# Cross-attention on one core: two neighbouring scores wait for their banks together, ahead of the first

### What does this kernel compute?

```python
qn = layer_norm(q, q_norm_g, q_norm_b)
kvn = layer_norm(kv, kv_norm_g, kv_norm_b)
Q = (qn @ Wq).reshape(B, N_q, NUM_HEADS, D_HEAD).transpose(0, 2, 1, 3)
K = (kvn @ Wk).reshape(B, N_kv, NUM_HEADS, D_HEAD).transpose(0, 2, 1, 3)
V = (kvn @ Wv).reshape(B, N_kv, NUM_HEADS, D_HEAD).transpose(0, 2, 1, 3)
scores = jnp.einsum('bhqd,bhkd->bhqk', Q, K) / jnp.sqrt(jnp.float32(D_HEAD))
attn = jax.nn.softmax(scores, axis=-1)
ctx = jnp.einsum('bhqk,bhkd->bhqd', attn, V).transpose(0, 2, 1, 3).reshape(B, N_q, D_ATTN)
out = q + jax.nn.gelu(ctx @ Wo + bo, approximate=False)
```

### What was edited?

Places of a step's sequence are paired: an even place with the odd one behind it. If the other score of the pair is one that is computed in this step, the even place makes both waits, first that of the odd place's bank and then its own, and the odd place makes none. Where the other score isn't computed (at the two ends of the whole run), a place makes its own wait. What each wait asks for, the banks and the order of all work stay as they are.

```diff
         def score_bank(eng, b, s, kind, i):
-            back = bank_before(PER_STEP * s + SCORE_AT[(s, kind, i)], PER_STEP * NU, NSCORE)
+            at = SCORE_AT[(s, kind, i)]
+            if valid(b if SCORES[s][at ^ 1][0] == "st" else unit(b, s, 1)[0]):
+                if at % 2 == 0:
+                    bank_free(eng, b, s, at + 1)
+                    bank_free(eng, b, s, at)
+            else:
+                bank_free(eng, b, s, at)
+            return score_at(s, kind, i)
+
+        def bank_free(eng, b, s, at):
+            back = bank_before(PER_STEP * s + at, PER_STEP * NU, NSCORE)
             while back > -2 * PER_STEP * NU:
...
                     wait(eng, exp_done if kind2 == "st" else max_done, 16 * (NU * b3 + u3) + i2 + 1)
                     break
                 back = bank_before(back, PER_STEP * NU, NSCORE)
-            return score_at(s, kind, i)
```

### Where does the old version spend its time?

How to read it: one execution, slowest core, us unless ns; L and a number is a source line. 1 busy time by engine, 2 the same in 40 slices (tenths; PEclk the granted TensorE clock), 3 DMA queues, 4 the chain that set the end, 5 groups by cost and what they waited for, 6 DMA issues and landing times.

```text
span 3252.7 us, 49985 instructions
## 1 busy us (share of the span) xinstructions
PE 3221.7 (99%) x16611; PEld 2124.3 (65%) x16611; DVE 2255.8 (69%) x4769; ACT 2281.0 (70%) x3985; POOL 2315.2 (71%) x1544
## 2 busy tenths in 40 slices
PE   8999999999999999999999999999999999999998
PEld 5566666666666666666666666666666666666664
DVE  6677667676676676666766766766667767667664
ACT  5677666777767777667767667776777676677765
POOL 3677776777677777777776677777777766777765
PEclk9999999999999999999999999999999999999999
DMA  4534444444445344443444454444434444544432
GB/s 152 123 95 117 127 113 121 106 119 120 114 114 135 102 117 125 110 125 102 123 117 117 114 126 112 117 120 110 130 97 125 118 119 114 124 114 115 120 87 78
DMA packets 193009, 376.84 MB, mean 116 GB/s; under 512 B 22625, under 2 KB 22641, under 8 KB 188658
## 3 DMA queue, kind: packets, MB, share of 16 engines
q1 hardware_dynamic: 192288, 372.86, 44.1%
q10 hardware_dynamic: 466, 0.80, 0.1%
HBM read 138.42 MB, written 33.82 MB: 53 GB/s over the span
## 4 chain that ended last, share of the span: by engine, by line
PE 97%; DVE 1%; ACT 1%; issue 1%; POOL 0%; DMA 0%; ACTq 0%; POOLq 0%; DVEq 0%
PE gen L867 42%; PE score L895 15%; PE score L887 15%; PE ctx L915 14%; PE gen L858 4%; PE gen L955 4%; PE gen L977 1%; DVE maxes L717 1%; ACT probs L574 0%; ACT q_stack L628 0%; PE score L799 0%; DVE stats L736 0%; PE gen L848 0%; POOL probs L486 0%; PE score L848 0%
## 5 line engine op out<-in xcount | busy, mean ns | idle before, releaser
L486 POOL TENSOR_TENSOR probs<-probs 128x1024 f32<-128x1024 f32 x762 | 1802.3, 2398 | 284.3 <-PE ctx L915 278.3
L717 DVE TENSOR_REDUCE maxes<-score 128x1 f32<-128x512 f32 x2048 | 1295.6, 682 | 217.2 <-PE score L895 215.1
L574 ACT ACTIVATE probs<-score 128x512 f32<-128x512 f32 x2048 | 1089.9, 621 | 136.8 <-PE score L887 133.1
L895 PE MATMUL score<-k_stack,q_stack 128*128 128x512 f32 x2048 | 757.9, 411 | 2.8 <-DVE maxes L717 1.9
L887 PE MATMUL score<-q_stack,k_stack 128*128 128x512 f32 x2048 | 695.5, 406 | 7.1 <-ACT q_stack L628 6.9
L895 PEld LDWEIGHTS score<-k_stack,q_stack 128*128 128x128 f32 x2048 | 377.3, 188 | 226.6 <-ACT probs L574 83.4
L887 PEld LDWEIGHTS score<-q_stack,k_stack 128*128 128x128 f32 x2048 | 373.6, 188 | 203.2 <-DVE maxes L717 68.2
L915 PE MATMUL ctx<-probs,v_sb 128*32 128x512 f32 x4096 | 492.5, 598 | 0.0
L867 PE MATMUL gen<-cT,w_k 128*128 128x512 f32 x1536 | 459.7, 398 | 0.2 <-DVE q_nat L699 0.2
L867 PE MATMUL gen<-w_v,cT 128*128 128x512 f32 x1536 | 458.1, 393 | 0.0
L867 PE MATMUL gen<-xT,w_q 128*128 128x512 f32 x1536 | 446.9, 393 | 0.0
(11 more groups left out here) (89 smaller groups left out, 2767.2 us busy)
## 6 DMA issues: line engine op xcount, KB each, us to landing
k_stack<-k_nat SPq DMA_DIRECT2D x384, 256.0 KB, 5.0
q_stack<-q_nat SPq DMA_DIRECT2D x381, 256.0 KB, 4.4
tok<-in_x SPq DMA_DIRECT2D x132, 256.0 KB, 6.0
tok<-in_ctx SPq DMA_DIRECT2D x128, 256.0 KB, 7.0
q_stack<-zero_rows SPq DMA_DIRECT2D x128, 256.0 KB, 3.3
res<-in_x SPq DMA_DIRECT2D x124, 256.0 KB, 2.7
out<-res SPq DMA_DIRECT2D x124, 256.0 KB, 2.0
probs<-in_L_xattn_Wq SPq DMA_DIRECT2D x1, 1024.0 KB, 8.2
```

Of the source, the lines that this page charges most:

```text
L486: pool.tensor_tensor(probs[:, c + 1, heads], probs[:, c + 1, heads], probs[:, c, heads], ALU.add).then_inc(pool_added, 1)
L574: act.activation(probs[:, n, part, :], score_at(s, "st", i)[:], ACT.Exp, scale=SCALE).then_inc(exp_done, 1)
L717: dve.tensor_reduce(maxes[:, u1 % 2, SROW + i:SROW + i + 1], score_at(s, "s", i)[:], AX_X, ALU.max, negate=True).then_inc(max_done, 1)
L895: pe.matmul(score_bank(pe, b, s, "s", i)[:, :], q_stack[:, u1 % 2, n, P * part:P * (part + 1)], k_stack[:, u1 % 2, n, :], start=True, stop ...
```

### How fast was the old version?

| | |
|---|---|
| median of three runs | 3255.53 us (3254.92 to 3257.0) |
| the profiled execution | 3254.48 us, span 3252.7 us |
| busy: TensorE matmul / weight load | 3221.7 us (99%) / 2124.3 us (65%) |
| busy: VectorE / ScalarE / GpSimd | 2255.8 us (69%) / 2281.0 us (70%) / 2315.2 us (71%) |
| granted TensorE clock | 0.998 of full speed |

### What happened to the run time?

Change in run time: +8.1%.

| | before | after |
|---|---|---|
| median | 3255.86 us (3254.92 to 3257.0) | 3518.82 us (3518.19 to 3519.79) |
| TensorE matmul busy | 3221.7 us (99%) | 3350.0 us (95%) |
| granted TensorE clock | 0.998 | 0.998 |

The change makes the kernel slower: ratio 1.0808 (95% interval 1.0789 to 1.0826), 263 us more. The forecast was slower, but 3285 us.

The account below looks back on a forecast made before the run. The prediction took TensorE to bound the kernel. It added 30 us for 272 stalls at 0.11 us, other terms cancelling, to 3255.5 us: 3285 us, range 3250 to 3325, with chance 0.62 for slower.

Parts of the forecast that it names:

- TensorE bounds the kernel: Where the change acts, TensorE carries 97% of the chain of waits, so its stalls count unless later ones shrink.
- no wait is saved: In the pairs of scores, the change takes no wait out of the program; it moves one of two ahead.
- a wait that is already met: At scores whose waits are already met, nothing changes; no time was put on it.
- The forecast's rival: Two stalls of one pair become one: 136 pairs at 0.19 us, giving 3230 us; chance of faster 0.16.
- the number of late pairs: Of 544 scores stalled on their bank's reader, half, 272, were taken as second places.
- later stalls that shrink: Later TensorE stalls that shrink give back as much as newly late first places and held-up products add.
- the price of a late pair: Half a slot of a score on TensorE, 0.11 us, for each of 272 stalls: 30 us lost.
- more where a gen or ctx product lies between the two: A first score held behind a late second reader loses more than one 0.23 us slot there; no size given.
- the 30 us of the forecast: Total loss over all pairs: 272 stalls of second places at 0.11 us each.
- up to one slot of 0.23 us: If the second reader is late, the first score, which could have run meanwhile, loses up to this.

### Why was the prediction right in direction and far off in size?

**Main cause.** The kernel takes 263 us more (3518.8 for 3255.9 us) because TensorE, which works in list order, asks for the second score's bank before the first score and before the products that stand between the two scores of a pair, not behind them. That work used to cover the time that ScalarE or VectorE needs to read the bank; now TensorE stands idle for it. With the change made only in the 1120 pairs that have products between, the kernel took 3505.1 us, 249 us more than before; with it only in the 928 pairs that have nothing between, 3290.8 us, 35 us more.

**Right: TensorE bounds the kernel, so its stalls count.** The forecast read that from TensorE's 97% share of the chain of waits. It held: with one of the 64 pairs of a batch waiting as before, the rest of the change kept, the kernel took 3478.8 us. The 40 us that came back are close to what the trace promised for this pair (1.36 us of later `ctx` start times 32 batches is 44 us).

**Right: no wait is saved, and a wait that is already met costs next to nothing.** The kernel before with 1822 met waits more took 9.7 us longer, 5 ns each on average. The change with 1216 of its wait instructions taken out again, its dependencies kept, took 3518.3 us, as with them. So neither the second wait's instruction nor its removal explains anything here. The forecast's rival, in which two stalls of a pair become one and 26 us are gained, was not seen in any run.

**Wrong: the number of late pairs.** The forecast read 544 late scores from the trace of before (540, as four of them are counted with their load and with their matmul) and took half, 272, as the ones whose wait would move. It let later stalls that shrink balance newly late places. A trace counts the waits that are late where they stand now. It does not count those that are met only because other work stands ahead of them, and these are what the change uncovers. In the trace of after, the first scores of 16 pairs of a batch, 512 in the run, start 0.13 to 1.20 us later behind their predecessor than before, all of them in pairs with products between. The matmuls of 330 scores wait for a reader, where it was 4. Little was given back: with all pairs changed, the work outside the pairs takes 15 us less than before. With the adjacent pairs changed alone it was more, 57 us lost in them in the trace and 22 us back elsewhere. The pair that was undone left the other three steps of the batch at their times (25.87, 25.37 and 33.13 us, against 25.87, 25.36 and 33.11 us).

**Wrong: the price of a late pair.** It was set at half a slot of a score, 0.11 us, with "more where a gen or ctx product lies between the two" put among the terms that cancel. That remark was the main term. The 512 late pairs lose 255 us in the trace, 0.50 us each, more than four times the estimate; and there are nearly twice as many. The dearest one, read in the timeline, cost 1.36 us: ScalarE has two other items ahead of the exponential that frees the bank, and 16 `ctx` products had been covering them. That the 30 us of the forecast come near the 35 us of the adjacent pairs alone is a coincidence: the sum was meant for all pairs.

**Half and half: what is held up.** With the early wait placed behind the first score, so that only the products between stand behind it, the kernel took 3383.1 us: 127 of the 249 us stay, 122 us go. So the products held up and the first score held up cost about the same. The second half is in size one slot of a score for each late pair: between the trace with the wait ahead of the first score and that with the wait behind it, the 512 late pairs differ by 117 us, 0.23 us each. The first score runs in that time where it isn't held. The forecast had this term, "up to one slot of 0.23 us", and halved it. Two of the 16 pairs of a batch give back more, about 0.4 us, and four less; why is open.

### What carries over to other kernels?

Make a wait on an in-order engine as late as possible: directly ahead of the first instruction that needs it. Moving it ahead costs whatever the work between had been covering, and the wait instructions themselves were worth little here, 9.7 us for 1822 at most. To price a wait that moves ahead, compute for each place when its releaser is done and when the engine would ask for it now; the stalls that the trace shows today don't tell it, since waits that other work covers don't appear among them. Here the trace of before would have given the size. For each pair, take the end of the reader that frees the second score's bank, less the start of the first score, where that is positive. Summed over the run, this gives an estimate of 298 us for the pairs with products between, where 249 us were measured, and of 16 us for the adjacent pairs, where it was 35.

### What did the runs show of the hardware?

A wait instruction on TensorE that is met costs about 5 ns of the kernel's time on average (9.7 us for 1822); taking 1216 of them out of the slower kernel changed its time by 0.5 us. That the busy time of the same 16611 matmuls rises by 128 us when they wait more was not expected either: of the 264 us added to the span, half shows as busy time, since neighbouring matmuls overlap less and the scores are drawn longer, and only the other half as idle time, so the distance between starts has to be read.
